# Other modelled durations and ranks for a kernel whose engine orders come from a scheduler, and the mean squares of three batches on GpSimd

## The edit

Most modelled durations are replaced by others, each engine adds a fixed latency (`TAIL`) to when a step counts as ended, and a hop from one engine to another counts 0.05 us (0.25 us to GpSimd) in the place of 0.2 us. `PATIENCE`, the share of a step's duration by which a step of lower rank may start later and still be taken first, goes from 0.2 to 0.075. The table `NUDGE` adds to the rank of all steps of 33 groups, a group being a kind with its first index (the batch or the expert layer). The plans of stages 0 and 1 of the first expert layer get later ranks. The step `mean_square` of batches 1 to 3 moves from VectorE (one reduction over 16 columns and one short operation) to GpSimd (four halving additions and the short operation); batch 0 stays on VectorE. Nothing else of what the engines compute changes.

Cut to its core (the other lines replace one duration by another in the same way):

```diff
--- before.py
+++ after.py
@@ -80,19 +80,35 @@
 OUTPUT_BANKS = (5, 6)
 
 
+
+
+NUDGE = {("combT", 0): 11, ("combT", 1): -22, ("combT", 3): -2, ("cosines", 3): 2, ("down", 0): 0.3,
+         ("first", 2): -4, ("first", 3): 5, ("gate_up", 0): 1, ("gate_up", 1): 24, ("load_x",): 0.3,
+         ("main", 0): 19, ("main", 1): 1.3, ("main", 2): 4, ("mem_out", 1): -3.4, ("mem_out", 3): -5,
+         ("plan", 0): 38, ("plan", 1): 28, ("pow", 2): -24, ("project", 1): 15, ("qkv", 3): 13,
+         ("scatter", 1): 12, ("second", 0): 22, ("second", 2): -1.4, ("shift", 1): 22, ("shift", 3): 12,
+         ("stats", 0): 15, ("stats", 2): 34, ("store", 0): 3, ("turn", 0): 16, ("values", 0): 57,
+         ("values", 1): -1, ("values", 3): -18, ("xT", 1): -4}
+
+
 class Work:
 
 
 
 
     WARM_FROM, WARM_UNTIL, WARM_GAP, WARM_STEP = 3.0, 30.0, 0.5, 0.2
-    HOP, PATIENCE = 0.2, 0.2
+    HOP, PATIENCE = 0.05, 0.075
+
+    TAIL = {"PE": 0.16, "ACT": 0.1, "DVE": 0.09, "POOL": 0.04, "SP": 0.0}
+
+    SLOW_HOP = 0.25
 
     def __init__(self):
         self.steps = {}
 
     def add(self, engine, rank, time, kind, *a, after=(), behind=(), lands=0.0, banks=(), emptied=None):
-        self.steps[engine, kind, *a] = (rank, time, tuple(after), tuple(behind), lands, banks, emptied)
+        rank += NUDGE.get((kind, *a[:1]), 0)
+        self.steps[engine, kind, *a] = (rank, time, tuple(after), tuple(behind), lands + self.TAIL[engine], banks, emptied)
 
@@ -150,7 +166,8 @@
             for u in users[s]:
                 needs[u] -= 1
                 if not needs[u]:
-                    ready[u] = max([ends[p] + (self.HOP if p[0] != u[0] else 0.0) for p in self.steps[u][2]]
+                    hop = self.SLOW_HOP if u[0] == POOL else self.HOP
+                    ready[u] = max([ends[p] + (hop if p[0] != u[0] else 0.0) for p in self.steps[u][2]]
                                    + [issued[p] for p in self.steps[u][3]])
...
-    w.add(POOL, r(), 3.2, "sines", b, after=made + [(POOL, "constants")] + last)
-    w.add(e, r(), (3.0, 1.7)[b == 0], "cosines", b, after=made + [(POOL, "constants")] + last)
-    w.add(ACTE, r(), 1.3, "square", b, after=made + [(DVE, "mean_square", b - 1)] * (b > 0))
-    w.add(DVE, r(), 1.8, "mean_square", b, after=[(ACTE, "square", b)])
-    w.add(ACTE, r(), 0.6, "inv_rms", b, after=[(DVE, "mean_square", b)] + last)
-    w.add(e, r(), (3.0, 1.5)[b == 0], "rotate", b, after=[(POOL, "sines", b), (e, "cosines", b)])
-    w.add(POOL, r(), 0.3, "clear", b, after=old + [(POOL, "presets"), (DVE, "presets")])
-    w.add(e, r(), (0.7, 0.45)[b == 0], "keys", b, after=[(ACTE, "inv_rms", b), (e, "rotate", b), (POOL, "presets")]
+    w.add(POOL, r(), 4.2, "sines", b, after=made + [(POOL, "constants")] + last)
+    w.add(e, r(), (2.8, 2.4)[b == 0], "cosines", b, after=made + [(POOL, "constants")] + last)
+    w.add(ACTE, r(), 1.17, "square", b, after=made + [(rotates(b - 1), "mean_square", b - 1)] * (b > 0))
+    w.add(e, r(), (4.2, 1.7)[b == 0], "mean_square", b, after=[(ACTE, "square", b)])
+    w.add(ACTE, r(), 0.48, "inv_rms", b, after=[(e, "mean_square", b)] + last)
+    w.add(e, r(), (2.9, 1.48)[b == 0], "rotate", b, after=[(POOL, "sines", b), (e, "cosines", b)])
+    w.add(POOL, r(), 0.15, "clear", b, after=old + [(POOL, "presets"), (DVE, "presets")])
+    w.add(e, r(), (0.6, 0.34)[b == 0], "keys", b, after=[(ACTE, "inv_rms", b), (e, "rotate", b), (POOL, "presets")]
           + [(PE, "keysT", b - 1)] * (b > 0))
-    w.add(PE, r(), 0.25, "keysT", b, after=[(e, "keys", b)], banks=m, emptied=(ACTE, "keysT", b))
-    w.add(ACTE, r(), 0.6, "keysT", b, after=[(PE, "keysT", b)]
+    w.add(PE, r(), 0.23, "keysT", b, after=[(e, "keys", b)], banks=m, emptied=(ACTE, "keysT", b))
+    w.add(ACTE, r(), 0.5, "keysT", b, after=[(PE, "keysT", b)]
           + [(SP, "place_keys", b - 2, g) for g in range(NG) if b >= 2])
     for g in range(NG):
-        w.add(SP, r(), 0.9 if b == g == 0 else 1.8, "place_keys", b, g, after=[(ACTE, "keysT", b)] + [(PE, "second", b - 1, g, NU - 1)] * (b > 0),
+        w.add(SP, r(), 1.2 if b == g == 0 else 2.4, "place_keys", b, g, after=[(ACTE, "keysT", b)] + [(PE, "second", b - 1, g, NU - 1)] * (b > 0),
               behind=[(SP, "place_keys", b, g - 1)] * (g > 0), lands=1.8)
...
-    w.add(PE, r(), 1.9, "router", f, b, after=[(ACTE, "turn", 2 * f, b, kc) for kc in range(KC)], banks=banks,
+    w.add(PE, r(), 1.73, "router", f, b, after=[(ACTE, "turn", 2 * f, b, kc) for kc in range(KC)], banks=banks,
           emptied=(DVE, "top2", f, b))
-    w.add(DVE, r(), 2.4, "top2", f, b, after=[(PE, "router", f, b)] + prior)
-    w.add(ACTE, r(), 0.25, "choose", f, b, after=[(DVE, "top2", f, b)])
-    w.add(DVE, r(), 0.9, "choose", f, b, after=[(DVE, "top2", f, b), (SP, "load_late")])
-    w.add(PE, r(), 0.5, "rank", f, b, after=[(DVE, "choose", f, b)], banks=banks, emptied=(DVE, "place", f, b))
-    w.add(DVE, r(), 0.9, "weigh", f, b, after=[(ACTE, "choose", f, b), (DVE, "choose", f, b)])
-    w.add(DVE, r(), 1.0, "place", f, b, after=[(PE, "rank", f, b)], behind=[(DVE, "weigh", f, b)])
+    w.add(DVE, r(), 1.3, "top2", f, b, after=[(PE, "router", f, b)] + prior)
+    w.add(ACTE, r(), 0.1, "choose", f, b, after=[(DVE, "top2", f, b)])
+    w.add(DVE, r(), 0.55, "choose", f, b, after=[(DVE, "top2", f, b), (SP, "load_late")])
+    w.add(PE, r(), 0.17, "rank", f, b, after=[(DVE, "choose", f, b)], banks=banks, emptied=(DVE, "place", f, b))
+    w.add(DVE, r(), 0.57, "weigh", f, b, after=[(ACTE, "choose", f, b), (DVE, "choose", f, b)])
+    w.add(DVE, r(), 0.82, "place", f, b, after=[(PE, "rank", f, b)], behind=[(DVE, "weigh", f, b)])
     for k in range(2):
         for i in range(NT):
...
 def release(w, f, n, rank, banks):
 
-    w.add(PE, rank, 0.3, "count", f, n, after=[(DVE, "choose", f, b) for b in range(STAGES[n][0])], banks=banks,
+    w.add(PE, rank, 0.1, "count", f, n, after=[(DVE, "choose", f, b) for b in range(STAGES[n][0])], banks=banks,
           emptied=(DVE, "plan", f, n, 3 if n == 1 else 0))
     prior = [(DVE, "plan", f, n - 1, 3)] if n else [(DVE, "down", f - 1, TILES - 1)] if f else [(DVE, "presets")]
-    for part, time in enumerate((1.6, 1.7 if n == LAST else 1.2, 1.7 if n == LAST else 1.2, 1.4)[:4 - (n == LAST)]):
+    for part, time in enumerate((1.4, 1.7 if n == LAST else 1.2, 1.7 if n == LAST else 1.2, 1.95)[:4 - (n == LAST)]):
         w.add(DVE, rank, time, "plan", f, n, part, after=[(DVE, "plan", f, n, part - 1)] if part else
               [(PE, "count", f, n)] + prior)
...
-        w.add(PE, times[i + 1], 0.6, "combT", b, i, after=[(POOL, "main", b, i, kc) for kc in range(KC)], banks=(3, 4),
+        w.add(PE, times[i + 1], 0.89, "combT", b, i, after=[(POOL, "main", b, i, kc) for kc in range(KC)], banks=(3, 4),
               emptied=(ACTE, "combT", b, i))
-        w.add(ACTE, times[i + 1], 0.4, "combT", b, i, after=[(PE, "combT", b, i)]
+        w.add(ACTE, times[i + 1], 0.28, "combT", b, i, after=[(PE, "combT", b, i)]
...
         norm(w, 0, b, spread(t0 + 0.3 * (t1 - t0), t0 + 0.7 * (t1 - t0), 16), m)
         route(w, 0, b, spread(t0 + 0.7 * (t1 - t0), t1, 16), m)
-    release(w, 0, 0, unit(BU * (B - 1) + 8), M_BANKS)
-    release(w, 0, 1, unit(BU * (B - 1) + 28), M_BANKS)
+    release(w, 0, 0, unit(BU * B - 2), M_BANKS)
+    release(w, 0, 1, unit(BU * B + 2), M_BANKS)
     release(w, 0, 2, tail + 2, TAIL_BANKS)
     for j in range(TILES):
         rank = tail + 20 + 3 * j + 8 * max(0, j - MIXED)
@@ -1648,6 +1665,14 @@
                         link(pool.tensor_tensor(rota[:, :, NH:], v[:, :, NH:], turned(0, 1, NG), ALU.mult))
                     elif kind == "rotate":
                         link(pool.tensor_tensor(rota[:], rota[:], rotb[:], ALU.add))
+                    elif kind == "mean_square":
+                        (b,) = a
+                        pool.wait_ge(squared, b + 1)
+                        halves = sq[:].rearrange("p i h d -> p (i h) d")
+                        for n in (HD // 2, HD // 4, HD // 8):
+                            link(pool.tensor_tensor(halves[:, :, 0:n], halves[:, :, 0:n], halves[:, :, n:2 * n], ALU.add))
+                        link(pool.tensor_tensor(ms[:], halves[:, :, 0], halves[:, :, 1], ALU.add))
+                        pool.tensor_scalar(msv[:], ms[:], 1.0 / HD, RMS_EPS, ALU.mult, ALU.add).then_inc(ms_ready, 1)
                     elif kind == "keys":
                         (b,) = a
                         pool.wait_ge(inv_ready, b + 1)
```

More of the change, by code:

```diff
@@ L221, in front @@
               behind=[(SP, "place_keys", b, g - 1)] * (g > 0), lands=1.8)
-    w.add(e, r(), (2.4, 1.25)[b == 0], "queries", b, after=[(ACTE, "inv_rms", b), (e, "rotate", b), (e, "keys", b),
+    w.add(e, r(), (1.95, 1.13)[b == 0], "queries", b, after=[(ACTE, "inv_rms", b), (e, "rotate", b), (e, "keys", b),
                                                             (DVE, "presets")] + old)
@@ L241, in scores @@
             columns = nr * (i + 1) * P / S
```

(74 more changed lines are left out.)

36 lines of the change are left out of this document (17 added, 19 removed).

## The computation

```python
# x: (4, 512, 256), float32
x = x + attention(layernorm(x), wq, bq, wk, bk, wv, bv, wo, bo, q_norm_scale, k_norm_scale)
x = x + experts(layernorm(x), Wr, Wg, Wu, Wd)
x = x + memory(layernorm(x), Wq, Wo, bank_weights, memories, memory_norms)
x = x + experts(layernorm(x), Wr, Wg, Wu, Wd)
# attention: 16 query heads in 4 groups, head size 16, float16, causal
q, k = rope(rmsnorm(q, q_norm_scale)) * 0.25, rope(rmsnorm(k, k_norm_scale))
ms = mean(square(q), -1)                 # rmsnorm: q * rsqrt(ms + 1e-6) * scale
probs = softmax(where(causal, q @ k.T * 0.25, -big)); out = probs @ v @ wo + bo
# experts: 8 experts, the best 2 for each row, inner size 176
top_w, top_i = top_k(softmax(x @ Wr), 2); h = silu(x @ Wg[e]) * (x @ Wu[e]); y = h @ Wd[e]
# memory: 16 heads of 16, 4 banks
s = elu(x @ Wq.T) + 1
out = sum_n(softmax(bank_weights)[n] * (s @ memories[n]) / max(s @ memory_norms[n], 1e-6)) @ Wo.T
```

## Where the time went without the edit

| | before |
|---|---|
| median of 3 runs | 594.4 us (590.7 to 595.21) |
| profiled execution, its own time | 592.43 us |
| its span in the profile | 590.6 us |
| TensorE matmul busy | 506.1 us (86%) |
| VectorE busy | 381.5 us (65%) |
| ScalarE busy | 273.2 us (46%) |
| GpSimd busy | 232.5 us (39%) |

### Its profile

How to read it: one execution, slowest core, us unless ns; L and a number is a source line. 1 busy time by engine, 2 the same in 40 slices (tenths; PEclk the granted TensorE clock), 3 DMA queues, 4 the chain that set the end, 5 groups by cost and what they waited for, 6 DMA issues and landing times.

```text
span 590.6 us, 10879 instructions
## 1 busy us (share of the span) xinstructions
PE 506.1 (86%) x3399; PEld 341.0 (58%) x3399; DVE 381.5 (65%) x1096; ACT 273.2 (46%) x625; POOL 232.5 (39%) x249
## 2 busy tenths in 40 slices
PE   7798998898989599969999868999966997999860
PEld 4445655665645456747777536557635675777640
DVE  3799999788899763564444655667667565344561
ACT  3567976986756375513333413632321441333310
POOL 5407035174130321373333445356264446333320
PEclk9999997998999879979999998899979897999985
DMA  8961000120122210363334474110142146333673
GB/s 330 372 150 22 22 10 11 64 74 11 55 90 65 73 37 28 117 171 112 103 109 146 96 143 71 37 54 33 43 135 71 61 136 176 115 107 108 206 240 115
DMA packets 43591, 60.83 MB, mean 103 GB/s; under 512 B 5648, under 2 KB 38096, under 8 KB 42768
## 3 DMA queue, kind: packets, MB, share of 16 engines
q1 hardware_dynamic: 33552, 38.30, 21.6%
q0 software_dynamic: 9984, 21.83, 12.5%
HBM read 28.89 MB, written 25.00 MB: 91 GB/s over the span
## 4 chain that ended last, share of the span: by engine, by line
PE 49%; DVE 8%; DMA 5%; issue 4%; POOL 2%; ACT 1%; SPq 0%; POOLq 0%; ACTq 0%; DVEq 0%
PE PS L1029 14%; PE PS L1046 10%; PE PS L1075 4%; DMA ys<-yo,xin 3%; PE PS L1038 3%; PE PS L1084 3%; PE PS L1092 2%; PE PS L1010 2%; PE PS L919 2%; PE PS L978 2%; PE PS L1056 2%; PE PS L967 1%; DMA xin<-xs 1%; PE PS L896 1%; POOL xall L1700 1%
## 5 line engine op out<-in xcount | busy, mean ns | idle before, releaser
L1706 POOL DMA_INDIRECT ys<-yo,xin x78 | 75.3, 965 | 135.2 <-DVE yo L1550 129.9
L1029 PE MATMUL PS<-wexp,xTt 128*128 x312 | 111.2, 481 | 1.7 <-ACT xTt L1214 1.2
L1327 DVE TENSOR_REDUCE smax<-PS 128x1 f32<-128x512 f32 (+3 forms) x176 | 104.1, 634 | 9.3 <-PE PS L898 7.9
L1176 ACT ACTIVATE prob<-PS 128x512 f16<-128x512 f32 (+1 forms) x176 | 92.3, 559 | 26.3 <-PE PS L921 24.2
L1691 POOL DMA_INDIRECT xs<-xn,pos x64 | 62.9, 983 | 74.4 <-DVE pos L1424 57.4
L1046 PE MATMUL PS<-wexp,hT 88*128 x312 | 83.2, 391 | 2.1 <-ACT hT L1226 2.1
L1537 DVE SCALAR_TENSOR_TENSOR sg<-th,PS 128x176 f32<-128x176 f32 x78 | 26.2, 336 | 84.3 <-ACT th L1220 84.2
L896 PE MATMUL PS<-kbd,qT 128*128 128x512 f16 (+1 forms) x176 | 62.5, 371 | 8.4 <-DVE smax L1327 5.6
L919 PE MATMUL PS<-qT,kbd 128*128 128x512 f16 (+3 forms) x256 | 66.1, 315 | 3.5 <-ACT prob L1176 2.9
L1029 PEld LDWEIGHTS PS<-wexp,xTt 128*128 128x128 f32 x312 | 56.4, 199 | 21.2 <-issue 4.9
L1046 PEld LDWEIGHTS PS<-wexp,hT 88*128 88x128 f32 x312 | 57.4, 195 | 15.3 <-issue 4.1
(11 more groups left out here) (199 smaller groups left out, 840.8 us busy)
## 6 DMA issues: line engine op xcount, KB each, us to landing
xin<-xs SPq DMA_DIRECT2D x78, 129.0 KB, 2.2
kbd<-ys SPq DMA_DIRECT2D x10, 512.0 KB, 4.8
wexp<-in_experts SPq DMA_DIRECT2D x4, 1216.0 KB, 18.3
xs<-zeros SPq DMA_DIRECT2D x32, 129.0 KB, 3.9
xn<-xn SPq DMA_DIRECT2D x8, 512.0 KB, 3.7
xall<-ys POOLq DMA_DIRECT2D x6, 512.0 KB, 6.0
xall<-in_x SPq DMA_DIRECT2D x4, 512.0 KB, 7.7
out<-xall SPq DMA_DIRECT2D x4, 512.0 KB, 3.2
```

What stands on the lines that cost most here:

```text
L1029: mm = pe.matmul(PS[:, bank, 0:2 * FI], xTt[:, j % NXT, kc * P:(kc + 1) * P], wexp[:, bass.ds(expert[f, j], 1), kc * 2 * FI:(kc + 1) * 2 * FI]
L1176: act.activation(prob[:, u % NPR, 0:nr * w], PS[:, bank, 0:nr * w], ACT.Exp, scale=ATT_SCALE)\
L1327: dve.tensor_reduce(smax[:, i, REP * g + r0:REP * g + r0 + nr], PS[:, bank, 0:nr * w].rearrange("p (r w) -> p r w", r=nr), AX.X, ALU.max). ...
L1706: pool.indirect_dma_start(ys[f], bass.IndirectOffsetOnAxis(xin[:, j % NXIN, D + 1:D + 2].bitcast(I32), axis=0), yo[:, j % NYO], None).then ...
```

## Forecast, written ahead of the run

VectorE and TensorE together were taken to bound the attention, TensorE alone the expert tiles, with holes at the memory layer. Sum: 594.4 - 4 (mean squares) - 3 (plans) - 4 (durations and ranks) = about 583 us, range 571 to 595 us.

## Timing with the edit

Change in run time: -7.4%.

| | before | changed |
|---|---|---|
| median of 10 runs | 594.8 us (590.7 to 597.64) | 550.8 us (547.99 to 554.69) |
| ratio, 95% interval | | 0.9265 (0.9232 to 0.9298) |
| span in the profile | 590.6 us | 551.4 us |
| TensorE matmul busy | 506.1 us (86%) | 494.6 us (90%) |
| VectorE busy | 381.5 us (65%) | 374.8 us (68%) |

What follows compares the result with a forecast made beforehand.

Steps and rivals of the forecast that it cites:

- the third term of the sum: In the memory stretches and at the expert layers' seams, modelled durations nearer the trace and shifted ranks gain 4 us.
- The mean squares: In the attention, moving three batches' reduction and short operation off VectorE frees 7 to 8 us, of which 4 count.
- The plans: Plans of stages 0 and 1 leave the row maxima, where plan and shift delay TensorE from 201.35 to 207.4 us: 3 us.
- The other side: Steps placed too early block engines in fixed orders, ending near 604 us; chance 0.08 for slower by over 1%.

## Looking back

### Why the direction was right and the size wrong

The prediction was faster, 583 us, in a range from 571 to 595 us. The kernel takes 550.8 us, 44 us less than before in place of the forecast 12.

**The main cause is the order of the steps that the scheduler makes with other durations and latencies.** With nothing of the change but the new durations and the constants (hop, patience, latency of each engine), the same work on the same engines took 565.1 us, ratio 0.9494 (0.9435 to 0.9554) to the kernel before: 30 of the 44 us. TensorE is the busiest engine, and its idle time went from 84.5 to 64.3 us in that kernel and to 56.8 us in the whole change. The PSUM banks go with the order and weren't held still by themselves. The old model had it that the routing's `top2` step takes VectorE 2.4 us, where the trace of the kernel before shows it from 196.33 to 197.70 us, 1.4 us; that `combT` takes TensorE 0.6 us, where its eight matmuls take 0.89 us in the chain of waits; and that a hop takes 0.2 us everywhere. A step that is believed late is ordered late, and on an engine with a fixed list everything behind it waits on the chip.

That the orders gain because the durations are truer, and not only because they are others, is argued and not shown. For it speaks that all four kernels with the new durations and no table beat the kernel before: 578.3 us with the steps' durations alone, 565.1 us with the constants too, 559.7 us with the later plans as well, 574.3 us with the squares on top. No kernel had its durations moved away from the trace, so part of the gain may be a lucky order.

**The step that failed is the third term of the sum.** The prediction gave "modelled durations nearer the trace and the shifted ranks" 4 us, together, and looked for them in the memory layer and at the seams of the expert layers only; for the attention it counted nothing. The durations and constants alone are worth 30 us, the table 23 us on top of the rest (574.3 us with an empty table against 550.8 us). Of the 30 us, 12 us lay in the attention and 9 us in the memory layer. I had read 22 us of TensorE's idle time in the memory layer's stretches and then counted on little of it, and in the attention I held VectorE, busy 28.0 of 30 us in one stretch, for the limit. It was not: over the whole attention VectorE was busy 162.5 of 185.3 us and TensorE 162.8, so each stood still for some 22 us. Another order took 13 of TensorE's. In the changed kernel TensorE is idle for 9.6 us in the attention (22.6 before) and 7.2 us in the memory layer (20.3 before).

**The clock was left out.** TensorE's busy time fell by 11.5 us, some 10 of them with the same work. Busy time multiplied by the mean granted clock is nearly the same in both kernels, 506.1 x 0.937 = 474 us and 494.6 x 0.958 = 474 us; over all the kernels that were run it lies between 471 and 484 us, so this is an estimate, good to some per cent. The clock was down behind the longest hole: after TensorE had stood still for 5.7 us in the kernel before, it worked for 4.5 us at 0.50 of full speed. From 168 to 216 us of that kernel the clock stood at 0.86 in the mean, with TensorE idle for 10.5 us; the last quarter of the changed kernel's attention is at 1.00 with half a microsecond idle. The total of idle time alone does not give the clock: the constants, added to the new durations of the steps, took 2.3 us of idle time and 9.7 us of busy time, with the mean clock up from 0.934 to 0.956. In the memory layer the same 64 matmuls took 635 ns in place of 685 ns in the mean.

**The mean squares: right in kind; the size depends on the rest.** I counted 4 us. Moved alone to GpSimd they gave 9 to 10 us (585.1 us, ratio 0.9846); with all the rest of the change in place, taking them back costs about 4 us (554.6 us), with the intervals touching; that this is the counted size is partly luck. And in the order of the empty table they do harm: durations with later plans have a ratio of 0.9469, durations, later plans and squares 0.9644. GpSimd needs 3.8 us for the last batch, a little less than the 4 to 5 us estimated, and ScalarE, for which I feared a longer wait for the result, no longer waits for the moved batches (4.4 us before); its 3.2 us for batch 0, which stays on VectorE, are as they were.

**The plans: the hole was read rightly, its worth depends on the rest.** In the kernel before, TensorE stood still for 5.71 us behind a plan. With the durations alone, moving the plans gave nothing that can be measured (0.9469 against 0.9494); in the changed kernel, moving them back costs 14 us (565.0 us), against my 3 us. The parts of this change don't add: 30 for the durations, 10 for the squares, and no measurable step for the plans would be 40 us, but these three together without the table gave 21 us. That the squares are at fault there was shown by the ratios 0.9469 and 0.9644; by which wait they act in that order stays open.

**The other side,** steps placed too early for lack of slack, did not come true as a whole: from 30 to 216 us TensorE's waits for row maxima and shifts fell from 13.1 (5.6 and 7.5) to 6.2 us (4.5 and 1.7). What comes nearest to it is a table with its values dealt to other groups, 582.3 us, 32 us worse than the table of the change, though still faster than the kernel before.

### What to carry to other kernels

Where the order of an engine's list is made by a model, measure its durations in a trace before anything else; it cost no instruction here, and new durations and latencies gave two thirds of the gain, half by the durations of the steps and half by hops, latencies and patience. Idle time spread over both of two nearly full engines is not a bound. Here another order took 26 of the 43 us that TensorE was idle in the attention and the memory layer, and some 10 us of busy time went with a higher mean clock: such idle time is what may be won, and a term of nearly nothing for it needs a reason. A table of rank shifts belongs to one set of durations and steps: after any change of them it must be fitted again, and the parts must be judged together, on the chip, since a replay in the model missed by up to 18 us from one order to another.

### What the runs showed of the hardware that I had not expected

A short instruction of VectorE can last until an addition on GpSimd beside it ends. The operation that makes `msv` from `ms` (80 columns) takes 0.30 us in batch 0, but in batch 3 of the kernel before it took 2.27 us and ended at 135.77 us, 0.06 us behind the end of the addition with two inputs that GpSimd had begun at 132.83 us. The timelines of both engines:

```profile
133.50 2.27 DVE L1299 TENSOR_SCALAR msv<-ms 128x80 f32<-128x80 f32 x1
...
132.83 2.88 POOL L1650 TENSOR_TENSOR rota<-rota,rotb 128x1280 f32<-128x1280 f32 x1
```

The same happened to a comparison with two inputs in the changed kernel, which takes 0.29 us at its shortest; its end at 421.01 us is 0.16 us behind that of GpSimd's pair of additions:

```profile
419.44 1.41 POOL L1738 TENSOR_TENSOR qa<-qa 128x256 f32<-128x256 f32 x2
...
419.71 1.30 DVE L1456 TENSOR_TENSOR pl_cmp<-pl_tmp,late_rows 128x128 f32<-128x128 f32 x1
```

The Trainium skill says the same in SBUF — State Buffer, "Who interferes with whom": one of the two engines gets the ports that they share for its whole instruction and the other stands still until then. Both traces agree, 2.27 us against 0.30 us and 1.30 us against 0.29 us. By this the squares on VectorE cost more than their 1.5 us and 0.3 us there, and moving them alone gave more than their plain busy time would say. That this explains the whole gain of 9 to 10 us was not shown, since the orders were made anew with the move.
